# Attention in one kernel: queries fetched tile by tile, and a head's transfers split into five pieces behind five tiles

## The edit

Queries are no longer held by the head. `load_q` fetches one tile from HBM straight into `q_tile`, in two DMAs of 32 KB, one for each partition half; SP issues them at the start of its step for tile g, for tile g+2 (after the scores of tile g are done), ahead of the four transposes of tile g. ACT's copies go, and so do the buffers `q_head`.

A head's other transfers are five, each behind a tile of its own on ACT: in head h, tile 0 the keys of head h+1 into one partition half, tile 1 into the other, tile 2 the store of head h-1, tile 3 the first half of the values of head h+1, tile 30 their second half. The keys and the values have semaphores of their own, and PE waits for the values only at the first product with them. At the start SP issues the queries of tile 0, the keys of head 0, the queries of tile 1, the values of head 0, and then head 1. So that tiles 0 to 3 stand by themselves, the loop over tiles now begins at tile 4. The arithmetic is the same.

```diff
-    loaded = [sem(f"head_loaded{j}") for j in range(2)]
+    k_loaded = [sem(f"k_loaded{j}") for j in range(2)]
+    v_loaded = [sem(f"v_loaded{j}") for j in range(2)]
+    q_loaded = [sem(f"q_loaded{u}") for u in range(2)]
...
         step(Tile(h, j, hp, 0, 0, opening, closing, first=True))
-        step(Tile(h, j, hp, 1, 1, opening, closing))
-        with eng.Fori(1, QT // 2 - 1) as it:
+        for t in range(1, 4):
+            step(Tile(h, j, hp, t, t % 2, opening, closing))
+        with eng.Fori(2, QT // 2 - 1) as it:
...
-    def load(eng, h, j):
-        rows = ds(h * DH, DH)
+    def load_k(eng, h, j, half):
+        part = slice(DH * half, DH * half + DH)
+        eng.dma_start(kf[j][part], k_full[ds(h * DH, DH), :].rearrange("d (c two n) -> d two c n", two=2, n=CH)[:, half]).then_inc(k_loaded[j], 16)
+
+    def load_v(eng, h, j, half):
+        part = slice(half * QT // 2, (half + 1) * QT // 2)
+        eng.dma_start(vv[j][:, part, :].rearrange("p t c -> p (t c)"),
+                      v_split[h, :, half * L // 2:(half + 1) * L // 2]).then_inc(v_loaded[j], 16)
+
+    def load_q(eng, h, t, u):
         for half in range(2):
-            part = slice(DH * half, DH * half + DH)
-            eng.dma_start(kf[j][part], k_full[rows, :].rearrange("d (c two n) -> d two c n", two=2, n=CH)[:, half]).then_inc(loaded[j], 16)
-            eng.dma_start(qf[j][part], q_full[rows, :]).then_inc(loaded[j], 16)
-        eng.dma_start(vv[j][:, :, :].rearrange("p t c -> p (t c)"), v_split[h]).then_inc(loaded[j], 16)
+            eng.dma_start(qcur[u][DH * half:DH * half + DH, :], q_full[ds(h * DH, DH), ds(t * P, P)]).then_inc(q_loaded[u], 16)
...
             def step(s):
+                if s.q_after:
+                    sp.wait_ge(s_ready, ONE + (s.g + 1) * PAIR)
+                    stand(sp, stood)
+                    load_q(sp, s.h + 1 if s.q_next_head else s.h, s.u if s.q_next_head else s.t + 2, s.u)
                 for c in range(PIECES):
...
-            load(sp, 0, 0)
-            load(sp, 1, 1)
+            load_q(sp, 0, 0, 0)
+            load_k(sp, 0, 0, 0)
+            load_k(sp, 0, 0, 1)
+            load_q(sp, 0, 1, 1)
+            load_v(sp, 0, 0, 0)
+            load_v(sp, 0, 0, 1)
+            for half in range(2):
+                load_k(sp, 1, 1, half)
+                load_v(sp, 1, 1, half)
...
+                    if k == 0 and first:
+                        pe.wait_ge(v_loaded[j], ONE + (hp + 1) * 32)
...
-                        pe.wait_ge(q_ready, ONE + s.g + 3)
+                        pe.wait_ge(q_loaded[s.u], ONE + (s.g2 + 2) * 32)
                         if s.q_next_head:
-                            pe.wait_ge(loaded[s.j2], ONE + (s.hpa + 1) * 16 * LOADS)
+                            pe.wait_ge(k_loaded[s.j2], ONE + (s.hpa + 1) * 32)
...
-                if s.q_after:
-                    tile_of(s)
...
-                if s.store_before:
-                    store(act, s.h - 1, 1 - s.j)
-                if s.load_after:
-                    load(act, s.h + 1, 1 - s.j)
+                if s.static and not s.opening:
+                    if s.t < 2 and not s.closing:
+                        load_k(act, s.h + 1, 1 - s.j, s.t)
+                    if s.t == 2:
+                        store(act, s.h - 1, 1 - s.j)
+                    if s.t == 3 and not s.closing:
+                        load_v(act, s.h + 1, 1 - s.j, 0)
+                    if s.t == QT - 2 and not s.closing:
+                        load_v(act, s.h + 1, 1 - s.j, 1)
```

More of the change, by code:

```diff
@@ L429, in attention_phase @@
     BLOCKS = PW // P
-    qf = [sb(f"q_head{j}", [P, L]) for j in range(2)]
     kf = [sb(f"k_head{j}", [P, 4, CH]) for j in range(2)]
@@ L445, in attention_phase @@
     ps_o = ctx.enter_context(nc.psum_tensor("ps_o", [P, 2, CH], F32))
-    loaded = [sem(f"head_loaded{j}") for j in range(2)]
-    q_ready, s_ready, s_copied, max_ready, exp_ready = sem("q_ready"), sem("s_ready"), sem("s_copied"), sem("max_ready"), sem("exp_ready")
+    k_loaded = [sem(f"k_loaded{j}") for j in range(2)]
+    v_loaded = [sem(f"v_loaded{j}") for j in range(2)]
+    q_loaded = [sem(f"q_loaded{u}") for u in range(2)]
+    s_ready, s_copied, max_ready, exp_ready = sem("s_ready"), sem("s_copied"), sem("max_ready"), sem("exp_ready")
     t_ready, hi_act, hi_dve, lo_ready, pv_done = sem("t_ready"), sem("hi_act"), sem("hi_dve"), sem("lo_ready"), sem("pv_done")
@@ L464, in attention_phase, with __init__ @@
     class Tile:
-        def __init__(s, h, j, hp, t, u, opening, closing, first=False, last=False):
+        def __init__(s, h, j, hp, t, u, opening, closing, first=False, last=False, pair=None):
             s.h, s.j, s.hp, s.t, s.u = h, j, hp, t, u
             s.g = h * QT + t
+            s.g2 = h * (QT // 2) + (t // 2 if pair is None else pair)
             s.before, s.after = not (first and opening), not (last and closing)
@@ L477, in __init__ @@
             s.oh_again = isinstance(t, int) and t == 1 and not opening and not (isinstance(hp, int) and hp == 0)
-            s.store_before = isinstance(t, int) and t == 1 and not opening
-            s.load_after = s.store_before and not closing
+            s.static = isinstance(t, int)
+            s.opening, s.closing = opening, closing
     def tiles(eng, h, j, hp, step, opening, closing):
         step(Tile(h, j, hp, 0, 0, opening, closing, first=True))
-        step(Tile(h, j, hp, 1, 1, opening, closing))
-        with eng.Fori(1, QT // 2 - 1) as it:
+        for t in range(1, 4):
+            step(Tile(h, j, hp, t, t % 2, opening, closing))
+        with eng.Fori(2, QT // 2 - 1) as it:
             for u in range(2):
-                step(Tile(h, j, hp, it * 2 + u, u, opening, closing))
+                step(Tile(h, j, hp, it * 2 + u, u, opening, closing, pair=it))
         step(Tile(h, j, hp, QT - 2, 0, opening, closing))
@@ L553, in transposes, with values @@
                 last.then_inc(t_ready, 1)
-            def values(hi=None, low=None):
+            def values(hi=None, low=None, first=False, hp=0):
                 if hi:
@@ L578, in step @@
                         low = (s.g, s.u, s.j, k - LAG - 1) if k > LAG else (s.g - 1, 1 - s.u, s.jb, PIECES - 1) if s.before else None
-                        values((s.g, s.u, s.j, k - LAG), low)
+                        values((s.g, s.u, s.j, k - LAG), low, s.static and s.t == 0, s.hp)
                     elif s.before:
@@ L594, in step @@
                     values(None, (s.g, s.u, s.j, PIECES - 1))
-            pe.wait_ge(loaded[0], ONE + 16 * LOADS)
             pe.wait_ge(ident_copied, ONE + 1)
-            pe.wait_ge(q_ready, ONE + 1)
+            pe.wait_ge(k_loaded[0], ONE + 32)
+            pe.wait_ge(q_loaded[0], ONE + 32)
             for p in range(PAIR):
                 scores(0, 0, 0, p)
-            pe.wait_ge(q_ready, ONE + 2)
+            pe.wait_ge(q_loaded[1], ONE + 32)
             for p in range(HALF):
@@ L639, in step @@
                         exps(s.g + 1, 1 - s.u, c)
-                if s.store_before:
-                    store(act, s.h - 1, 1 - s.j)
-                if s.load_after:
-                    load(act, s.h + 1, 1 - s.j)
+                if s.static and not s.opening:
[7 more added lines that the diff above has]
+                        load_v(act, s.h + 1, 1 - s.j, 1)
             act.preload_act_table(ACT.Exp)
-            act.wait_ge(loaded[0], ONE + 16 * LOADS)
-            for u in range(2):
-                act.activation(qcur[u][:, :], qf[0][:, u * P:(u + 1) * P], ACT.Copy).then_inc(q_ready, 1)
             for c in range(3):
```

1 line of the change is left out of this document (removed).

## The computation

```python
qf = jnp.transpose(qn.reshape(b, g, cq, h * w), (0, 1, 3, 2))
kf = jnp.transpose(key_.reshape(b, g, cq, h * w), (0, 1, 3, 2))
vf = jnp.transpose(value.reshape(b, g, cq, h * w), (0, 1, 3, 2))
scores = jnp.einsum('bgnc,bgmc->bgnm', qf, kf) * (1.0 / math.sqrt(c))
attn = jax.nn.softmax(scores, axis=-1)
ctx = jnp.einsum('bgnm,bgmc->bgnc', attn, vf)
out = jnp.transpose(ctx, (0, 1, 3, 2)).reshape(b, c, h, w)
```

## Baseline

| | us |
|---|---|
| median of 3 runs | 8012.96 (8012.66 to 8014.34) |
| time of the profiled execution | 7983.15 |
| its span | 7981.2 |
| attention, first to last matmul of the scores | 360.0 to 2708.0 |

### Its profile

One profiled execution on the slowest core, in us unless ns is written; L12 is line 12 of the kernel. 1 busy time (PEld: TensorE's weight loads), 2 busy tenths in 40 slices (PEclk: granted clock), 3 DMA queues, 4 the chain that ended last, 5 costly groups with the idle time before them and its releaser, 6 DMA issues. The chain is left out here.

```text
span 7981.2 us, 140152 instructions
## 1 busy us (share of the span) xinstructions
PE 6932.5 (87%) x43076; PEld 4111.4 (52%) x43076; DVE 5846.9 (73%) x8015; ACT 4440.0 (56%) x7219; POOL 5711.2 (72%) x2792
## 2 busy tenths in 40 slices
PE   8798999899899759999999999999999986858992
PEld 6565666666566523443443444344444433536882
DVE  4486777787678648999899989989989996640116
ACT  2376777777677536656656665666566552212223
POOL 0187787787788529999999999999999995331006
PEclk9899999999999879999999999999999998978995
DMA  3467767767767641111211211121121112342113
GB/s 107 120 123 129 136 122 135 137 121 137 130 122 128 166 137 69 67 54 66 72 51 67 72 67 55 66 73 50 66 72 67 55 64 78 135 154 74 58 56 130
DMA packets 1256926, 755.82 MB, mean 95 GB/s; under 512 B 1113238, under 2 KB 1151796, under 8 KB 1235504
## 3 DMA queue, kind: packets, MB, share of 16 engines
q1 hardware_dynamic: 1233360, 677.46, 33.4%
q10 hardware_dynamic: 17120, 58.83, 2.9%
q0 software_dynamic: 6144, 16.33, 0.6%
HBM read 360.72 MB, written 123.73 MB: 61 GB/s over the span
## 5 line engine op out<-in xcount | busy, mean ns | idle before, releaser
L1492 DVE TENSOR_TENSOR_SCAN hh<-mb_ps_da,state,hh 128x512 f32<-128x512 f32 x2048 | 2496.0, 1273 | 126.4 <-POOL hh L1405 73.9
L1405 POOL TENSOR_TENSOR hh<-dtx,bb 128x1024 f32<-128x1024 f32 x1024 | 2399.6, 2369 | 214.6 <-PE mb_ps_y L1154 210.3
L661 POOL TENSOR_TENSOR p_lo<-prob 128x1024 bf16<-128x1024 f32 x1024 | 1906.8, 1893 | 803.1 <-ACT prob L612 664.6
L1295 ACT ACTIVATE mb_ps_da<-dt,amat 128x512 f32<-128x512 f32 x2048 | 1391.6, 686 | 1336.2 <-DVE hh L1492 1329.6
L1154 PE MATMUL mb_ps_y<-hh,ident 128*128 128x512 f32 x4096 | 1971.3, 609 | 17.4 <-POOL hh L1411 12.0
L676 DVE TENSOR_SCALAR_CACHE_REDUCE prob<-ps_s 128x1024 f32<-128x1024 f32 x1024 | 1213.8, 1223 | 487.5 <-PE ps_s L543 487.4
L1154 PEld LDWEIGHTS mb_ps_y<-hh,ident 128*128 128x128 f32 x4096 | 790.1, 195 | 962.5 <-issue 855.2
L612 ACT ACTIVATE prob<-prob,nmx 128x1024 f32<-128x1024 f32 x1024 | 1163.6, 1138 | 53.8 <-issue 19.5
L1499 DVE TENSOR_TENSOR hh<-hh,mb_ps_c 128x1024 f32<-128x1024 f32 x768 | 927.9, 1208 | 248.7 <-PE mb_ps_c L1143 214.6
L543 PE MATMUL ps_s<-k_head,q_tile 64*128 64x512 f32 x4096 | 1030.5, 622 | 46.2 <-ACT q_tile L648 45.8
L567 PE MATMUL ps_o<-v,hi_turned 128*128 128x128 bf16 x8192 | 841.0, 221 | 140.0 <-DMA lo_turned<-p_lo 138.6
(11 more groups left out here) (222 smaller groups left out, 8103.6 us busy)
## 6 DMA issues: line engine op xcount, KB each, us to landing
bb<-mb_bc SPq DMA_DIRECT2D x128, 1024.0 KB, 4.6
cc<-mb_bc SPq DMA_DIRECT2D x256, 256.0 KB, 3.1
lo_turned<-p_lo SPq DMA_TRANSPOSE x1024, 3.1
mb_u<-u SPq DMA_DIRECT2D x32, 512.0 KB, 3.2
m_dirs<-mo SPq DMA_DIRECT2D x32, 512.0 KB, 8.3
ex_w<-in_L_ffn_w SPq DMA_DIRECT2D x16, 1024.0 KB, 7.5
q_head<-q_full ACTq DMA_DIRECT2D x12, 1024.0 KB, 19.3
xbuf<-ml_zero SPq DMA_DIRECT2D x16, 640.0 KB, 5.5
```

The costliest lines, as they stand in the source:

```text
L661: pool.tensor_tensor(lo[:, c, :], prob[s.u][:, cs], hi_view[s.u][:, 2 * c * PW + 1:2 * (c + 1) * PW:2], ALU.subtract).then_inc(lo_ready, 1)
L1295: act.activation(ps_da[:, exp_bank(e), :], dt[:, j, blk, :], ACT.Exp, scale=amat[:, j, blk, r % S:r % S + 1]).then_inc(da_ready, 1)
L1405: pool.tensor_tensor(hh[:, r % RING], dtx[:, j, half(r // S)], bb[:, r % S, :].unsqueeze(1).broadcast_to([P, HK, CH]), ALU.mult).then_inc( ...
L1492: dve.tensor_tensor_scan(h, a, h, state[:, s.j, q % S, blk:blk + 1], ALU.mult, ALU.add).then_inc(scanned, 1)
```

## Forecast, written ahead of the run

PE was taken to set attention's pace, so only its waits counted: 153.0 + 16.7 - 12 = 157.7 us less, from the runs' median 8012.96 to 7855 us. Its own range was 7840 to 7885, for 8 in 10 7820 to 7925.

## Timing with the edit

Run time went down by 1.8%.

The changed kernel takes 7866.81 us (median of 4 runs, 7864.83 to 7870.35) against 8012.81 us before (median of 4 runs, 8003.94 to 8014.34): ratio 0.9821, 95% interval 0.9804 to 0.9838. That is 146.0 us less, 1.8%; forecast were 157.7 us less, 7855 us. The profiled execution took 7865.24 us with a span of 7863.4 us.

A forecast was written before the change was run, and what follows sets the result against it.

The forecast's parts named there:

- The six stalls go: Attention, tile 2 of heads 1 to 6: PE's stalls behind ACT's burst of store and loads vanish, 153.0 us less.
- The start: Start of attention: first matmul at 347.0 instead of 359.98, 13.0 us, and 3.7 us behind it; 16.7 us gained.
- The pieces: Split transfers in attention: store and value halves cost 0, 12 key halves 1 us each; 12 us, range 0 to 84.
- The queries: SP's pair of query loads per tile costs 0 in all 254 tiles; it costs only over 3.2 us a pair.
- The first rival: SP, ahead of each tile's transposes: query pairs over 3.2 us make PE wait, up to 381 us (8236); chance 5%.
- Rival 2: Keys crawl beside the transposes in attention: 84 us in place of 12, giving 7927 us; chance 12%.
- Rival 3: Pieces cost nothing and the unprofiled runs' stalls are all of the long sort: 42 us less, 7813 us; chance 13%.
- Rival 4: Pieces in tiles 0 to 3 add up, stalls shift: half of 153 us stays, 7931 us; chance 4%.
- The signs: Expected in the changed profile: tiles 1 to 5 at 8.55 us, low-part wait below 20 us, no clock fall in attention.
- The profile's own sum: Whole profiled execution: 7983.15 less the predicted gain of 157.7 us, giving 7825.5 us.

The follow-up runs named there:

- burst: Changed kernel, queries still fetched tile by tile, but a head's store, keys and values (3 MB, five DMAs) all issued behind tile 1: 7911.93 us.
- nokeys: Changed kernel without the key loads of heads 2 to 7 (12 transfers of 512 KB left out): 7856.62 us.
- spread: Changed kernel with pieces two tiles apart: keys behind tiles 0 and 2, store 4, values 6 and 30: 7851.95 us.
- spread_actq: Changed kernel with pieces two tiles apart and query loads issued by ACT instead of SP: 7838.23 us.
- double_q: Changed kernel with each query load issued twice, the second into a buffer nobody reads, four 32 KB DMAs a tile on SP: 8072.74 us.

## Afterwards

### Why the prediction came out as it did

- **The six stalls go (153.0 us).** Right. No tile over 13.4 us is left in either profile of the changed kernel, and `burst` shows that the large transfers in a row were the cause: with 3 MB in one queue the stalls return at 10.9 to 13.6 us each. That the two queues take turns packet by packet is read from the earlier trace rows alone; no run tests it.
- **The start (16.7 us).** Right: PE's first matmul was put at 347.0 and came at 347.13. Of the 3.7 us behind it, PE's wait for its first low part fell from 3.71 to 0.7, so 3.0 came.
- **The pieces (12 us).** This term was mis-sized. The loss that stayed is 28.8 us in the first and 31.6 in the second profile. Before, what was no stall of the six came to 160.8 - 153.0 = 7.8 us, of which 4.6 were the start's; so about 3 us of the rest belong to neither, and the pieces cost some 25 to 28 us. The halves of the keys were put at 1 us each and measured 0.7 to 1.0 (`nokeys`: 8.8 or 11.6 us for 12). The store and the values were put at 0 and cost the other 17 or so, which is also what stayed in `nokeys` (20.0 less the same 3). The step that failed is the one that took the store for free from one window of 8.56 us: the same window of the same kernel was 10.50 us in the second profile.
- **The queries (0 in 254 tiles).** Right for the ordinary tile, still 8.55 us, with loads that issue in 0.5 us and land in 2.1. But the reasoning behind its bound was wrong. I said that a pair costs nothing up to 3.2 us, adding SP's longest wait and the transposes' margin. A margin can be spent once, not in every tile: what recurs must fit into the list's own spare time. Two pairs, 2.5 us by their issues, made the kernel slower than before, where I had set the turning point at 3.8 us for a pair. The first rival, 5%, was nearer than its number said: the spare was 2.25 us, one pair took about 1.5 of it, and 0.76 stayed.
- **The others.** Rival 2, keys that crawl at 7 us each, did not come: lone halves land 5.4 to 6.5 us after their issue and not 15.7, and in `burst`, where each half has other large transfers beside it, 9.6 to 15.4, so it was the transfers around them that made them slow. Rival 3 is out as well: the pieces cost more and not nothing, and in the second profile of the kernel before the six stalls lost 20.3 to 29.8 us each, 149.2 together, and were not all of the long sort, though it took 17 us more than the first; that came in the main from the phases behind attention. Rival 4, half of the stalls staying, did not come, though its mechanism, lag that adds up from tile to tile, is the likely reading of `spread` and `spread_actq`.
- **The signs.** Most came: the query loads issue in 0.53 us and land in 2.1, the transposes land in 3.1 us in the median, PE's first scores come 8.9 us after SP's first DMA (338.19 to 347.13; said were 9 to 10). Four did not: the tiles behind the pieces are not 8.55 us, PE's wait for low parts is 23.8 us and not below 20, PE waited 2.5 us behind a half of the keys in the second profile (tile 1 of head 4), over the 2 us set for a piece, and the clock fell again inside attention, in one tile of the first profile and two of the second. By its own signs the prediction was thus wrong on what the pieces cost, and right on the rest.
- **The forecast** of 7855 us was 12 us low, and the pieces cost 13 to 16 us more than the 12 that I took. The profile's own sum, 7825.5 us, missed by 40: the same 13 and 27 us of other phases. Subtracting from the runs' median was what kept it close.

What stays open: why one and the same piece costs nothing in one head and 4 us in another, and in another head again in the next profile. The store landed after 4.5 to 7.4 us in the changed kernel, and the transposes in flight beside it as late as 8.4 us; no run here separates the packets' order from the code loading that shares the engines. In the dearest tile, 933 to 947 us, the two instruction queues moved one packet each, in 0.5% of the engines' time, which speaks against the code.

### What to carry to other kernels

When one queue's large transfers stall another queue's small ones, count the bytes that stand in a row, and cut the row: first by fetching late what is used late, then by gaps. Then add up the issuing queue's whole list for one period, wait by wait; its spare time, not the margin of one transfer, says what may be put there, and an engine that idles beside it can issue as well. A cost of zero read from one instance is a guess: look at every instance, or at a second profile.

### What the runs showed of the hardware

- An issue of a 32 KB load with 64 rows of 512 bytes takes 0.5 us on SP, landing 2.1 us after (median of 512), though it moves little: with four of them and four transposes in a tile the queue that issued was full and the DMA engines were not (a list of 9.27 us in a tile of 9.3, engines at 0.64).
- A DMA transpose of 128 x 1024 in bfloat16 takes 1.23 us to issue, and in `double_q`, where SP hardly waited (0.3 us from 780 to 1080 us), it started one every 1.6 us (four in 6.09 us).
- A stall can cost more than its length: in `burst` the clock averaged 0.69 and 0.67 over two stalled tiles, and PE was busy for 11.8 and 12.3 us with work of 8.55. In the changed kernel's dearest tile, 4.6 us longer, PE waited 2.7 us, the clock averaged 0.87 and PE was busy for 10.37 us; in the next dearest, 3.6 us longer, the clock stayed at 1.00.
- Phases whose instructions are the same took 4229, 4245, 4257 and 4244 us (Mamba and MLP together) in four profiles. A difference below some 28 us can't be read from two profiles' spans; the phase that was changed must be compared by itself.
